# Stages handed over by halves of the tokens without barriers, and the mixer's output product in three single passes

**Profile.** How to read it: one execution, slowest core, us unless ns; L and a number is a source line. 1 busy time by engine, 2 the same in 40 slices (tenths; PEclk the granted TensorE clock), 3 DMA queues, 4 the chain that set the end, 5 groups by cost and what they waited for, 6 DMA issues and landing times. The chain is left out here.

```text
span 945.8 us, 18405 instructions
## 1 busy us (share of the span) xinstructions
PE 817.4 (86%) x5355; PEld 678.5 (72%) x5360; DVE 702.6 (74%) x1295; ACT 630.8 (67%) x1082; POOL 292.4 (31%) x292
## 2 busy tenths in 40 slices
PE   4847687858958489999999999999999999998695
PEld 3744475757845478888888888888888888887584
DVE  4997955886465368787888888788787887886744
ACT  2743751746624568788787888868788787885472
POOL 2441001435643212222222222322222222222474
PEclk9988868979977679999999999999999999999798
DMA  6002651000010322222222222222222222210001
GB/s 216 0 3 73 90 71 67 0 1 1 0 45 0 81 68 89 75 87 73 84 88 75 89 78 90 74 81 87 77 87 72 84 86 76 88 62 32 1 0 44
DMA packets 72131, 59.05 MB, mean 62 GB/s; under 512 B 37600, under 2 KB 53728, under 8 KB 71968
## 3 DMA queue, kind: packets, MB, share of 16 engines
q1 hardware_dynamic: 70732, 57.08, 20.5%
q10 hardware_dynamic: 1364, 1.53, 0.6%
HBM read 54.13 MB, written 4.46 MB: 62 GB/s over the span
## 5 line engine op out<-in xcount | busy, mean ns | idle before, releaser
L1699 DVE SCALAR_TENSOR_TENSOR arena<-ps,arena 128x511 f32<-128x511 f32 (+2 forms) x192 | 143.9, 749 | 83.9 <-ACT arena L1510 68.4
L1656 POOL TENSOR_TENSOR arena<-arena 128x512 f32<-128x512 f32 x64 | 81.7, 1276 | 216.5 <-DVE arena L1707 203.8
L1638 POOL TENSOR_TENSOR HL<-arena,HH 128x512 fp32r<-128x512 f32 x64 | 69.9, 1093 | 192.5 <-DVE arena L1707 170.7
L1435 PE MATMUL ps<-arena 128*128 128x256 f32 x512 | 127.4, 391 | 0.6 <-DVE arena L1749 0.6
L1378 PE MATMUL ps<-XH,HH 128*128 128x512 f32 x256 | 114.8, 448 | 3.6 <-POOL HL L1638 3.6
L1516 ACT ACTIVATE arena<-ps 128x512 f32<-128x512 f32 x128 | 76.0, 594 | 54.1 <-PE ps L1399 54.1
L1435 PEld LDWEIGHTS ps<-arena 128*128 128x128 f32 x512 | 91.6, 188 | 22.9 <-DVE arena L1749 6.8
L429 PE MATMUL ps<-XH,ring 128*128 128x512 f32 x224 | 89.9, 401 | 14.5 <-DVE arena L525 10.6
L1378 PE MATMUL ps<-XL,HH 128*128 128x512 f32 x256 | 102.2, 399 | 0.0
L1378 PE MATMUL ps<-XH,HL 128*128 128x512 f32 x256 | 101.8, 398 | 0.0
L1416 PE MATMUL ps<-arena 128*128 128x128 f32 x768 | 96.1, 275 | 1.4 <-DVE arena L1728 1.4
(11 more groups left out here) (219 smaller groups left out, 1806.5 us busy)
## 6 DMA issues: line engine op xcount, KB each, us to landing
arena<-in_w_zx SPq DMA_DIRECT2D x64, 256.0 KB, 2.8
arena<-cs_rows SPq DMA_DIRECT2D x64, 256.0 KB
arena<-in_w_out SPq DMA_DIRECT2D x64, 128.0 KB, 9.1
W<-in_w SPq DMA_DIRECT2D x1, 2304.0 KB, 10.4
arena<-in_w_gu SPq DMA_DIRECT2D x1, 1536.0 KB, 15.4
feature_rows<-arena SPq DMA_DIRECT2D x8, 192.0 KB, 2.6
arena<-feature_rows SPq DMA_DIRECT2D x24, 64.0 KB, 3.1
X<-in_x SPq DMA_DIRECT2D x1, 1024.0 KB, 5.8
```

The lines of the kernel that those rows point to most:

```text
L1435: mm = pe.matmul(ps[:, BO0 + c // 2, (c % 2) * DIM:(c % 2 + 1) * DIM], YG[:, u % 2, c * P:(c + 1) * P], WOS[:, u % 2, :], start=False, sto ...
L1638: pool.tensor_tensor(WL[:, u % 2, :, :], WZX[:, u % 2, :, :], WH[:, u % 2, :, :].bitcast(fp32), ALU.subtract).then_inc(sem("m_wl"), 1)
L1656: pool.tensor_tensor(YA[:, back, :], YA[:, back, :], YQ[:, u % 2, :], ALU.add).then_inc(sem("m_ya"), 1)
L1699: dve.scalar_tensor_tensor(CV[:, u, s:SEQ], ps[:, BX, 0:SEQ - s], CVP[:, ds(t.tile(front, u), 1), TAPS - 1 - s:TAPS - s].squeeze(1), CV[:, ...
```

**Timings so far.**

| | before |
|---|---|
| time, median of 3 runs | 946.38 us (945.77 to 950.96) |
| the profiled execution's own time, its span | 947.57 us, 945.8 us |
| TensorE busy | 817.4 us (86%) |
| VectorE busy | 702.6 us (74%) |
| ScalarE busy | 630.8 us (67%) |
| GpSimd busy | 292.4 us (31%) |
| mean granted clock of TensorE | 0.93 of full |
| 600 to 700 us (mixer): TensorE, VectorE, ScalarE, GpSimd busy | 97.6, 80.8, 81.5, 29.0 us |
| 276 to 282 us (stage 3 to 4): TensorE, VectorE busy, clock | 0.3, 5.7 us, 0.50 |
| 875 to 880 us (stage 4 to 5): TensorE, VectorE busy, clock | 0.0, 4.7 us, 0.51 |

**Computes.**

```python
x = x + 0.5 * _L0_ffn_ref(_layernorm(x), ...)   # stage 0: 704 hidden, 8-bit weights
x = x + _L0_attn_ref(_layernorm(x), ...)        # stage 1: attention by random features
x = x + 0.5 * _L0_ffn_ref(_layernorm(x), ...)   # stage 2
x = x + 0.5 * _L1_ffn_ref(_layernorm(x), ...)   # stage 3: 1024 hidden, ternary weights
x = x + _L1_attn_ref(_layernorm(x), ...)        # stage 4: the mixer
x = x + 0.5 * _L1_ffn_ref(_layernorm(x), ...)   # stage 5

# both kinds of ffn
h = silu(x @ Wg.T) * (x @ Wu.T)
# L0: h @ Wd.T              L1: rms_norm(h) @ Wp.T

# the mixer: 64 heads of 64, so 4096 inner columns
z, xbc, dt = split(x @ W_in)
xbc = silu(causal_conv1d(xbc)); dt = softplus(dt + dt_bias)
y = ssd(x, dt, A, B, C, chunk=128) + D * x
yg = y * silu(z)
rms = rsqrt(mean(yg * yg) + 1e-5)
out = (yg * rms * norm_w) @ W_out
```

**Change tried.** Barriers go. The work at a change of stage is done by halves of the tokens (tiles 0 to 3, then 4 to 7): the last two slices' down products finish half 0 before half 1, X and its statistics are updated for each half, ScalarE (not VectorE) does the normalizing, and the transposes and first gate/up matmuls of half 0 need half 0 alone. Weight copies, loads and ScalarE's table load are issued ahead where only their buffers' last reader held them, and the input, the first weights and the output move in two parts. The ternary weights' transposes are split between ScalarE and VectorE, and the last slice's squares enter the sum of squares straight from SQ. In the mixer the output product takes three products of rounded parts (YGH with WOH, YGL with WOH, YGH with WOL), which ScalarE (YGH, WOH), GpSimd (YGL) and VectorE (WOL) make; the product of a step's second unit moves to the next step.

```diff
-        def ln_vector(dve, call, xn):
...
+        def ln_stats(dve, n):
+
+            vs.wait(dve)
+            for t in HALVES[n]:
+                vs.step(dve.bn_stats(stats[:, t, :], X[:, t, :]))
+            vs.wait(dve)
+            for t in HALVES[n]:
+                vs.step(dve.bn_aggr(mv[:, t, :], stats[:, t, :]))
+            vs.wait(dve)
+            vs.step(dve.tensor_scalar(negm[:, cols_of(n)], mv[:, cols_of(n), 0], -1.0, None, ALU.mult))
+            vs.step(dve.tensor_scalar(var[:, cols_of(n)], mv[:, cols_of(n), 1], LN_EPS, None, ALU.add))
+            vs.wait(dve)
+            dve.sem_inc(sem("ln_var"), 1)
+
+        def ln_pool(pool, call, n):
+            pool.wait_ge(sem("ln_var"), 2 * call + n + 1)
+            gs.step(pool.tensor_tensor(rstd[:, cols_of(n)], var[:, cols_of(n)], mhalf[:, cols_of(n)], ALU.pow))
+            gs.wait(pool)
+            pool.tensor_tensor(nmr[:, cols_of(n)], negm[:, cols_of(n)], rstd[:, cols_of(n)],
+                               ALU.mult).then_inc(sem("ln_rstd"), 1)
+
+        def ln_scalar(act, call, n, xn):
+            act.wait_ge(sem("ln_rstd"), 2 * call + n + 1)
+            for t in HALVES[n]:
+                act.activation(xn[:, t, :], X[:, t, :], ACT.Identity, bias=nmr[:, t:t + 1],
+                               scale=rstd[:, t:t + 1]).then_inc(sem("xn_ready"), 1)
...
             gate_up(c0 + J - 1, 1, Ticks(pe, c0 + J - 1, [-1, 0]))
-            down(c0 + J - 2, 0, Ticks(pe, c0 + J - 2, [0]))
-            down(c0 + J - 1, 1, Ticks(pe, c0 + J - 1, [0]))
+            ends = [(c0 + J - 2, 0, Ticks(pe, c0 + J - 2, [0])), (c0 + J - 1, 1, Ticks(pe, c0 + J - 1, [0]))]
+            half_down(*ends[0][:2], 0, ends[0][2])
+            half_down(*ends[1][:2], 0, ends[1][2]).then_inc(sem("half_down"), 1)
             if J == J1:
-
                 for n in range(2):
-                    pe.wait_ge(sem(f"sq_added{n}"), c0 - 2 * J0 + J + CREDIT)
+                    pe.wait_ge(sem(f"sq_added{n}"), c0 - 2 * J0 + J - 1 + CREDIT)
+                    pe.wait_ge(sem(f"sq_ready{n}"), c0 - 2 * J0 + J + CREDIT)
                 for t in range(TILES):
-                    mm = pe.matmul(ps[:, 4, t:t + 1], SQA[:, t // 4, (t % 4) * P:(t % 4 + 1) * P],
-                                   ones[:, 0:1], start=True, stop=True)
+                    pe.matmul(ps[:, 4, t:t + 1], SQA[:, t // 4, (t % 4) * P:(t % 4 + 1) * P],
+                              ones[:, 0:1], start=True, stop=True)
+                    mm = pe.matmul(ps[:, 4, t:t + 1], SQ[:, t // 4, (t % 4) * P:(t % 4 + 1) * P],
+                                   ones[:, 0:1], start=False, stop=True, skip_group_check=True)
                 mm.then_inc(sem("ssq_ready"), 1)
+            for c, par, tick in ends:
+                half_down(c, par, 1, tick).then_inc(sem("down_done"), 1)
...
                 def product(u):
-                    pe.wait_ge(sem("m_yg"), t.at(u))
-                    pe.wait_ge(sem("m_wos"), t.at(u))
+                    pe.wait_ge(sem("m_yl"), t.at(u))
+                    pe.wait_ge(sem("m_wol"), t.at(u))
                     for c in range(CHUNKS):
-                        mm = pe.matmul(ps[:, BO0 + c // 2, (c % 2) * DIM:(c % 2 + 1) * DIM],
-                                       YG[:, u % 2, c * P:(c + 1) * P], WOS[:, u % 2, :],
-                                       start=False, stop=True, skip_group_check=True)
+                        for y, w in ((YGH, WOH), (YGL, WOH), (YGH, WOL)):
+                            mm = pe.matmul(ps[:, BO0 + c // 2, (c % 2) * DIM:(c % 2 + 1) * DIM],
+                                           y[:, u % 2, c * P:(c + 1) * P], w[:, u % 2, :],
+                                           start=False, stop=True, skip_group_check=True)
                     mm.then_inc(sem("m_out"), 1)
...
+                if bk and late:
+                    product(b_ - 2)
                 if bk:
                     inter(a_)
...
+                if fr:
+                    turn_x(A)
+                    project_z(B)
                 if bk:
                     product(a_)
                 if fr:
-                    turn_x(A)
-                    project_z(B)
                     turn_x(B)
-                if bk:
+                if not fr:
                     product(b_)
...
+                def high_out(u):
+                    act.wait_ge(sem("m_yg"), t.at(u))
+                    act.wait_ge(sem("m_out"), t.at(u - 2))
+                    act.activation(YGH[:, u % 2, :], YG[:, u % 2, :], ACT.Copy).then_inc(sem("m_yh"), 1)
...
+                def low_out(u):
+                    pool.wait_ge(sem("m_yh"), t.at(u))
+                    pool.wait_ge(sem("m_out"), t.at(u - 2))
+                    pool.tensor_tensor(YGL[:, u % 2, :], YG[:, u % 2, :], YGH[:, u % 2, :].bitcast(fp32),
+                                       ALU.subtract).then_inc(sem("m_yl"), 1)
...
+                def low_weights(u):
+                    tile = t.tile(back, u)
+                    dve.wait_ge(sem("m_wos"), t.at(u))
                     dve.wait_ge(sem("m_out"), t.at(u - 2))
-                    dve.tensor_tensor(YG[:, u % 2, :], YY[:, u % 2, :], SZ[:, u % 2, :], ALU.mult).then_inc(sem("m_yg"), 1)
+                    dve.scalar_tensor_tensor(WOL[:, u % 2, :], WO[:, u % 2, :],
+                                             NP_[:, ds(tile, 1)] if not isinstance(tile, int) else NP_[:, tile:tile + 1],
+                                             WOH[:, u % 2, :].bitcast(fp32), ALU.mult, ALU.subtract).then_inc(sem("m_wol"), 1)
```

More of the change, by code:

```diff
@@ L9 @@
 from contextlib import ExitStack
+import itertools
 import concourse.bass as bass
@@ L87, in wait, with macaron @@
         eng.wait_ge(self.sem, self.n if n is None else n)
-def macaron(nc, a, stages=6):
+def macaron(nc, a):
     ctx = ExitStack()
@@ L163, in macaron @@
         SQA = fa.take(2, HALF)
-        FT = fa.take(2, DIM)
+        FTS = SQ
         R1, C1 = 2 * F1 // P, DIM
@@ L250, in macaron @@
         CSE = ma.take(2, SEQ)
+        CVP = ma.take(CT + 2, TAPS + 1)
+        DP = ma.take(CT)
+        NP_ = ma.take(CT)
         mp = Arena(loop_at)
@@ L290, in credit @@
                 eng.sem_inc(sem(n), CREDIT)
-        def ln_vector(dve, call, xn):
[L296 to L322, removed]
+        HALVES = (range(0, TILES // 2), range(TILES // 2, TILES))
@@ L375, in squares, with copies @@
                                        ALU.add).then_inc(sem(f"sq_added{n}"), 1)
-            if layer == 1:
+            def copies(par):
+                if stage == 0 and par == 0:
+                    pool.wait_ge(sem("w0_made"), 1)
+                if stage == 3:
+                    pool.wait_ge(sem("ternary_kept"), 1)
+                    pool.wait_ge(sem("ternary_kept_odd"), par)
+                if stage == 5 and par == 0:
+                    pool.wait_ge(sem("m_d"), 2 * BATCH * UNITS + 2 * CREDIT)
+                    pool.wait_ge(sem("m_out"), BATCH * UNITS + CREDIT)
+                for down in (False, True):
+                    ffn_ring(pool, par, layer, par, Ticks(pool, c0 + par, [-2]), down)
+            if stage == 0:
+                ln_pool(pool, 0, 0)
+                ln_pool(pool, 0, 1)
+                copies(0)
+                copies(1)
+                pool.wait_ge(sem("w0_made"), 2)
+            elif stage == 2:
+                copies(0)
+                copies(1)
+                ln_pool(pool, 2, 0)
+                ln_pool(pool, 2, 1)
+            else:
+                if stage == 3:
+                    ln_pool(pool, stage, 0)
+                    pool.wait_ge(sem("down_done"), c0 + CREDIT)
+                copies(0)
+                ln_pool(pool, stage, 1)
+                copies(1)
                 gs.step(pool.memset(SQA, 0.0))
                 gs.wait(pool)
-            for down in (False, True):
-                for par in range(2):
-                    ffn_ring(pool, par, layer, par, Ticks(pool, c0 + par, [-2]), down)
+                if stage == 3:
+                    pool.wait_ge(sem("ternary_kept"), J1 // 2)
+                    pool.wait_ge(sem("ternary_kept_odd"), J1 // 2)
             def body(k):
@@ L409, in ffn_tensor, with half_up @@
             split = SPLITS[stage]
-            if stage == 3:
-                ternary_tensor(pe)
-            ln_tensor(pe, stage, XN)
-            if stage == 3:
-                pe.wait_ge(sem("ternary_kept"), J1)
+            def half_up(c, par, n, order):
+                for g, k, part in order:
+                    mm = pe.matmul(ps[:, 4 + 2 * n + g, :], ring[:, par, (2 * g + k) * P:(2 * g + k + 1) * P],
+                                   part[:, k, n * HALF:(n + 1) * HALF],
+                                   start=(k == 0 and part is XH), stop=(k == DK - 1 and part is XL))
+                return mm
@@ new lines, in ffn_tensor, with gate_up, first_up @@
+            pairs = list(itertools.product(range(2), range(DK)))
+            def gate_up(c, par, tick):
```

(160 more changed lines are left out.)

295 lines of the change are left out of this document (145 added, 150 removed).

**Outcome.** Change in run time: +20.5%.

The changed kernel takes 1146.11 us (median of 4 runs, 1133.34 to 1146.71) against 946.08 us before (median of 4 runs): 1.205 times the time, 95% interval 1.2003 to 1.2097. The prediction was 890 us, between 871 and 911.

A forecast was written before the change was run, and what follows sets the result against it. The prediction took TensorE to bound the mixer (97.6 of 100 us busy at full clock). From 946 us it took 18 (mixer), 25 (five stage changes), 5 (start), 5 (end) and 3 (clock): 890 us, between 871 and 911.

The forecast's parts named there:

- 12 passes in 1.43 us for a product of 1.83 us save 26 us: Mixer output product on TensorE: 12 single passes replace the old product, saving 0.40 us a unit, 26 us over 64 units.
- The new work on ScalarE, GpSimd and VectorE lies beside the path: Mixer: per unit, ScalarE copy 0.6 us, GpSimd subtraction 1.1, VectorE operation 0.5, off the path; ScalarE about 7.4 of 7.9.
- Some small waits come back: Mixer: with ScalarE nearly full, some small waits return, so 18 us is counted as the saving instead of 26.
- the split waiting in series (991 us): Mixer: each unit's product waits 1.7 us for the split, +83 us over 64, against 38 gained; chance of slower 0.04.
- The clock gives back 3 us: Granted clock, which dropped to 1.2 GHz around each of five stage changes: perhaps 3 us gained.
- The change of stage by halves saves 38 us: Stage changes: 5 us at each of five, 5 at the start, about 5 at the end, perhaps 3 by the clock.

**Why the prediction was wrong.**

The prediction was 890 us, 6% faster; the kernel takes 1146 us, 1.205 times the time before. **Main cause: in TensorE's list, the output product of a step's second unit stands near the front of the next step, before the low part of its operand is made, so TensorE stands still 2.4 us once a step (33 times, 79 us) and falls to its lower clock as well.** With the same product on data that is always there, in the same place, the kernel took 1010 us: 133 of the 196 us by which the mixer had grown were gone. Moving that one call to a later place in the step, just ahead of the transposes of x, with no work taken away, brought it to 1009 us; there it covered a second wait in part. The account follows, each line from a run that adds one part to the run above it. The mixer's length is from its first projection of x to its last output product in each run's trace, and it is the surer measure: the work ahead of the mixer is the same in all the changed kernels, and yet its length varied by 10 us.

| what is added | whole time, as a ratio to the kernel before | difference, us | mixer's length, us | difference, us |
|---|---|---|---|---|
| (kernel before) | 1 | | 544.5 | |
| handover by halves without barriers | 1.0047 | +4 | 546.8 | +2 |
| 12 single passes, operands always there | 0.9912 | -13 | 537.7 | -9 |
| ScalarE's two rounding copies a step | 1.0178 | +25 | 562.0 | +24 |
| low parts on GpSimd and VectorE, second unit's product in the next step | 1.028 (one run) | +10 | 561.6 | 0 |
| first unit's product behind the transposes of x | 1.064 (one run) | +34 | 607.7 | +46 |
| passes wait for the real parts | 1.205 | +133 | 740.8 | +133 |

1. *TensorE bounds the mixer, and 12 passes in 1.43 us for a product of 1.83 us save 26 us.* The bound was read rightly: TensorE was busy 395.4 of 400 us at the full clock. The term was mis-sized. With nothing new on the other engines the passes saved 13 us of the whole time and 9 us of the mixer's length. The 1.83 us were the product of a step's first unit alone; that of the second took 1.61 us before the change (607.96 to 609.57 in its timeline), which leaves 19 us at most. In that second place the passes took 1.54 us, not 1.43, and in the first place the transposes behind them waited for the silu of x, and started 1.72 us after the product's start: the long fp32 product had been cover for ScalarE's table load (1.28 us) and silu. Busy time on the bounding engine can be cover for a latency, and then its removal is not a gain.

2. *The new work on ScalarE, GpSimd and VectorE lies beside the path, as ScalarE would have only 7.4 of 7.9 us a unit.* This step failed for ScalarE. It compared sums of busy time, and in this loop the places in the lists count. Two ScalarE copies of 0.6 us a step that nobody waited for cost 25 us over 32 steps, 0.8 us a step, since they stand ahead of the two table loads, and the silu and the exponentials behind those feed TensorE (waits of 0.5 and 0.6 us a step). For GpSimd and VectorE it held as far as their busy time goes: with their new work added, and nobody waiting for its results, a step took 17.10 us, against 17.09 without it. The Trainium skill, "ScalarE: Activation LUTs", section "What ACT_TABLE_LOAD costs", gives about 1283 ns for the load; the trace agrees (1.28 us), and both loads of a step sit in that chain.

3. *Some small waits come back; the split waiting in series (991 us) was the strongest way to slower, in a part of the 4% for slower.* This step failed most. What happened is near that rival, but not as it was priced: TensorE waited for the split of one unit of a step, not of both, and for 2.4 us each time, not 1.3, and the low clock came with the waits. The prediction named no place in the lists at which the new parts would be ready. The second unit's YG was done at 688.1; its high part was begun at 692.1 since ScalarE's list has it behind the copy of the turned x; its low part was begun at 694.0 since GpSimd's list has it behind a wait for VectorE's weights; it was done at 695.5; TensorE was there at 693.2 and stood until then. Likewise, the product of the first unit no longer stood between ScalarE's table load and the transposes of x, and TensorE stood there for 2.1 us a step (46 us of the mixer's length, by the run that put it back on data always there, with what the clock took).

4. *The clock gives back 3 us.* This step failed: in the mixer the clock took away some 54 us. With the product on data that was always there, 79 us of waits went, and 133 us of time; the granted clock of the stretch from 400 to 800 us rose from 0.89 to 0.96 with it. The stretches of one step of the changed kernel show it:

```profile
694.00:696.00 2.00, 0.48 (x4) 0.48 (x5) 0.87 (x2) 1.99 (x5) 1.97 (x2) 1.00 0.26 65
696.00:698.00 2.00, 2.00 (x14) 2.00 (x13) 1.72 (x3) 0.97 (x2) 1.95 (x2) 0.64 0.00 1
698.00:700.00 2.00, 2.00 (x12) 2.00 (x11) 0.00 (x0) 0.00 (x0) 0.00 (x0) 0.51 0.32 120
700.00:702.00 2.00, 2.00 (x22) 1.59 (x22) 0.54 (x1) 0.99 (x2) 0.00 (x0) 1.00 0.16 60
```

   TensorE stands until 695.5, starts again at the full clock, falls to 1.2 GHz a microsecond later although it is now busy without a gap (2.00 of 2.00), and is back at 2.4 GHz by 700. In between, 12 matmuls of 128x128 at 697.45 took 2.4 us, where 12 of the same line took 1.43 us at 704.69. The Trainium skill, "TensorE: Matmul & The Clock Gate", section "A second HAM failure mode: psum-queue depth-cycling", tells of a kernel in which short idle times between groups of matmuls made the clock swing between its two levels. By that report waits of 2 us a step were reason enough to expect a swing, and the trace agrees with it: 0.89 in the mixer with waits of 2.4 and 2.1 us a step, 1.00 with waits of 1.4 and 0.6 us in the kernel with the one call moved.

5. *The change of stage by halves saves 38 us (25 at five changes, 5 at the start, 5 at the end, 3 by the clock).* This step failed too: with the old product in place the kernel took 952.97 us against 949.15, 0.5% more than before. The gaps did shrink, by 31.6 us in sum, near the 35 us that were forecast; but in the same traces the four ffn stages grew by 34.9 us (from 44.6 to 51.0 in stage 0, from 47.0 to 57.7 in stage 5). A stage's first slice needs both halves of the tokens. The second half's rows come through down product, update, statistics, power, normalizing, transposes and split as before, and the work done early on the first half fell partly into the low clock. At the end of the ternary stages the sum of squares became twice as many matmul records and was put ahead of the second half's down products (4.8 us, where it took 1.92 us behind them), which then ran at the low clock. That split of the 34.9 us is read from one trace of each kernel; no run took these parts one at a time, and what each costs is not shown. The forecast had counted the waits at the border and not asked when the last half arrives.

**What to carry to other kernels.**

In a software-pipelined loop whose engines have fixed lists, a new producer chain is priced by laying one step of all lists on a time line: when is the operand ready, and when does the bounding engine come to it? Spare busy time on the other engines (18% on ScalarE here) says nothing on that; two copies of 0.6 us in the wrong places cost 0.8 us a step, and a call in the wrong place cost 137 us. A price read from one place in the step (1.83 us) does not hold for the other (1.61 us). Where a stage is split in halves, look at when its last half arrives, since the gain of the first is given back there unless the work between needs one half alone.

**What the runs showed of the hardware that was not expected.**

- The granted clock fell after waits of 2.4 and 2.1 us a step, in most steps of the loop (26 times between 400 and 800 us), and in the step shown it fell about a microsecond after TensorE had begun again, not during the wait: 1.00 from 694 to 696 us, with the wait in it, and 0.51 from 698 to 700 us, at full busy time. With the wait of 2.1 us alone it fell 10 times in the same stretch, and with waits of 1.4 and 0.6 us its mean was 1.00. The low clock cost about two thirds (54 us) of what the wait cost that was taken away with it (79 us).
- Single passes with 256 columns came every 0.12 us at 2.4 GHz and every 0.21 us at 1.2 GHz, so they lose nearly all that the clock loses. The 12 passes of one product took 1.43 us behind other matmuls and 1.54 us behind the transposes of x.
- With the old product put back and the stages still handed over by halves, the clock fell while TensorE was busy throughout (5.00 of 5.00 us, clock 0.73, from 935 to 940 us), in the middle of 32 matmuls with one output column. A wait of 1.2 us had ended at 934.24; whether that wait or those matmuls brought the fall, no run shows.
